# Tokens put by expert into tiles of one expert each, and the logarithm squared on ScalarE

### What is the reference?

```python
# 4096 tokens of 128; H = 16 heads of D = 8; 16 sequences of 256
def attn(x):
    spike = sigmoid(x @ Wimp.T + bimp) > spike_threshold
    alpha = sigmoid(x @ Walpha.T + balpha)                  # one per token and head
    q, k, v = split(x @ Wqkv.T + bqkv)
    euclid = q @ k.T / sqrt(D)
    inner = ...                                             # Lorentz product of the mapped q, k
    dist = arccosh(maximum(-inner, 1.0 + 1e-06))
    scores = (1 - alpha) * euclid + alpha * (-(dist * dist) / curv_k)
    y = (softmax(causal(scores)) * spike) @ v
    return y @ Wout.T + bout

def ffn(x):                                                 # 8 experts, W1[e] is 128 x 512
    e = argmax(softmax(x @ Wr.T))                           # one expert for each token
    inter = gelu(x @ W1[e] + b1[e])
    y = inter @ Wo + bo + x
    return layernorm(y, 1e-12) * gamma + beta

x = x + layernorm(attn(layernorm(x)))
x = x + layernorm(ffn(layernorm(x)))
```

### Which lines change?

In the attention, ScalarE squares the logarithm in place. VectorE's `mix` then does, for each head, one operation that multiplies by the head's factor and adds the scores from the bank; after the last of them one reduction over the chunk of 1024 columns gives its 4 or 8 row maxima. TensorE takes a bank back after the per-head operations, ahead of the reduction.

In the feed-forward part all 4096 tokens are normalised, and routed, first. The position of each token is counted so that each expert's tokens fill whole tiles of 128; 32 indirect DMAs of GpSimd write rows of 264 values (normalised token, residual, token number) to a buffer in HBM, which a DMA has filled with zeros at the kernel's start. Then 40 tiles (32 + 8, some partly or wholly empty) are read back in 10 groups of 4. An indirect DMA fetches the 256 KB of weights of each tile's expert, and the up-products are float32 matmuls with one expert only. The bias is added by VectorE, and an indirect DMA of each tile stores the result at its tokens' rows. Inverse roots are powers on GpSimd. The core of the diff, in the order of the file (in the parts for the expert stage the removed lines are left out):

```diff
+            rows_v = rows_d.rearrange("(j p) n -> p j n", p=P)
+            sp.wait_ge(zrow_ok, 2)
+            sp.dma_start(rows_v, zrow.unsqueeze(1).broadcast_to([P, SL, RW])).then_inc(xs_zero, 16)
...
+            sp.wait_ge(put_ok, 16 * NT)
+            sp.wait_ge(t_ps, NB * HALVES)
+            for g in range(TG):
+                if g >= XR:
+                    sp.wait_ge(out_ok[g - XR], 16 * G4)
+                sp.dma_start(xs[:, g % XR, :, :], rows_v[:, g * G4:(g + 1) * G4, :]).then_inc(xs_in[g], 16)
+            for g in range(TG):
...
+            def put(i):
+                at = bass.IndirectOffsetOnAxis(ap=posu[:, i:i + 1], axis=0)
+                nc.gpsimd.indirect_dma_start(out=rows_d, out_offset=at, in_=comb[:, i, :],
+                                             in_offset=None).then_inc(put_ok, 16)
+            def weights(j):
+                at = bass.IndirectOffsetOnAxis(ap=widx[:, j:j + 1], axis=0)
+                nc.gpsimd.indirect_dma_start(out=wbuf[:, j % WR, :], out_offset=None, in_=w1r,
+                                             in_offset=at).then_inc(w_in[j % WR], 16)
+            def send(g):
+                pool.wait_ge(fin_ok, g + 1)
+                for k in range(G4):
+                    at = bass.IndirectOffsetOnAxis(ap=xs[:, g % XR, k, 2 * C:2 * C + 1].bitcast(U32), axis=0)
+                    nc.gpsimd.indirect_dma_start(out=out, out_offset=at, in_=yw[:, g % YR, k, :], in_offset=None,
+                                                 bounds_check=N - 1, oob_is_err=False).then_inc(out_ok[g], 16)
+            def invert(v, given, count, done):
+                pool.wait_ge(given, count)
+                nc.gpsimd.tensor_tensor(v, v, power[:, 0:v.shape[1]], ALU.pow).then_inc(done, 1)
...
+            pool.wait_ge(xs_zero, 16)
+            pool.wait_ge(hs_ok, NG)
+            pool.wait_ge(x1_ok, NG)
+            pool.wait_ge(pos_ok, 1)
+            for i in range(NT):
+                put(i)
+            pool.wait_ge(own_ok, 2)
+            for j in range(WR):
+                weights(j)
+            for g in range(TG + 1):
+                for half in range(2):
+                    for j in range((g + 2) * G4 + 2 * half, (g + 2) * G4 + 2 * half + 2):
+                        if j < SL:
+                            pool.wait_ge(up_ps, j - WR + 1)
+                            weights(j)
+                    if g > 0 and half == 0:
+                        invert(grs[:, (g - 1) * G4:g * G4], sv1_ok, g, sr1_ok)
+                if g >= 2:
+                    send(g - 2)
+                if g > 0:
+                    invert(grs[:, (g - 1) * G4:g * G4], sv2_ok, g, sr2_ok)
+            send(TG - 1)
...
                     if used == "floor":
                         pe.wait_ge(w_ok, at * NC_ + n + 1)
                     else:
-                        pe.wait_ge(sc_ok, (at - 1) * NC_ + n + 1)
+                        pe.wait_ge(x_ok, (at - 1) * NC_ + n + 1)
...
+            def turn_slots(g):
+                pe.wait_ge(xs_in[g], 16)
+                reuse(pe, xt_ok, g - 1)
                 for k in range(G4):
+                    last = nc.tensor.transpose(tra[g % 2][:, k * P:(k + 1) * P], xs[:, g % XR, k, 0:C], ident[:, :])
+                last.then_inc(xt_ps, 1)
+            def up(j):
+                g, k = divmod(j, G4)
+                pe.wait_ge(xt_ok, g + 1)
+                pe.wait_ge(w_in[j % WR], 16 * (j // WR + 1))
+                reuse(pe, pre_ok, j - G4 + 1)
                 for f in range(FC):
+                    last = nc.tensor.matmul(pre_bank[j % G4][:, f * P:(f + 1) * P], wbuf[:, j % WR, f * P:(f + 1) * P],
+                                            xst[:, g % 2, k * P:(k + 1) * P], start=True, stop=True)
+                last.then_inc(up_ps, 1)
+            def down(j):
+                g, k = divmod(j, G4)
+                if k == 0:
+                    reuse(pe, yf_ok, g - 1)
+                y = y_bank[g % 2][:, k * C:(k + 1) * C]
+                nc.tensor.matmul(y, onesb, bo3, start=True, stop=False)
+                pe.wait_ge(gel_ok, j + 1)
+                for f in range(FC):
+                    last = nc.tensor.matmul(y, gel[:, j % GR, f, :], wos[:, f, :], start=False, stop=(f == FC - 1))
                 last.then_inc(dn_ps, 1)
+            pe.wait_ge(bt_ok, 1)
+            turn_slots(0)
+            up(0)
+            up(1)
+            for j in range(SL):
+                if j % G4 == 1 and j // G4 + 1 < TG:
+                    turn_slots(j // G4 + 1)
+                if j + 2 < SL:
+                    up(j + 2)
+                down(j)
...
+            def square(s, par, c):
+                act.wait_ge(l_ok, s * NC_ + c + 1)
+                nc.scalar.activation(za[:, par, c, :], za[:, par, c, :], ACT.Square).then_inc(sq_ok, 1)
...
                     if has_prev and c < 5:
                         evac_max(s - 1, c + 1)
+                    if work:
+                        square(s, par, c)
                     if has_prev and c < 5:
...
+            for g in range(TG + 1):
+                work, prev = g < TG, 0 < g
+                if work:
+                    gelu(g * G4)
+                if g >= 2:
+                    norm_y(g - 2, st2_ok, nm2_ok)
+                if work:
+                    gelu(g * G4 + 1)
+                    if g + 1 < TG:
+                        evac_slots(g + 1)
+                    gelu(g * G4 + 2)
+                if prev:
+                    norm_y(g - 1, st1_ok, nm1_ok)
+                if work:
+                    gelu(g * G4 + 3)
+            norm_y(TG - 1, st2_ok, nm2_ok)
...
             def mix(b, par, c, bank2):
-                tt = CHUNKS[c][0]
-                dve.wait_ge(l_ok, b * NC_ + c + 1)
+                tt, rows, quads = CHUNKS[c]
+                dve.wait_ge(sq_ok, b * NC_ + c + 1)
                 dve.wait_ge(v_ok, 2 * b + 1)
-                for h, col, width in heads_of(c):
-                    v = za[:, par, c, col:col + width]
-                    last = V.scalar_tensor_tensor(v, v, acb[:, par, tt * H + h:tt * H + h + 1], v, ALU.mult, ALU.mult)
-                last.then_inc(x_ok, 1)
-                dve.wait_ge(x_ok, b * NC_ + c + 1)
+                dve.sem_inc(seen)
                 dve.wait_ge(e_ps, b * NC_ + c + 1)
                 dve.sem_inc(seen)
                 for h, col, width in heads_of(c):
                     v = za[:, par, c, col:col + width]
-                    last = V.tensor_tensor_reduce(out=v, in0=bank2[:, col:col + width], in1=v, scale=1.0,
-                                                  scalar=-3.0e38, op0=ALU.add, op1=ALU.max,
-                                                  accum_out=mxs[:, par, tt * H + h:tt * H + h + 1])
-                last.then_inc(sc_ok, 1)
+                    last = V.scalar_tensor_tensor(v, v, acb[:, par, tt * H + h:tt * H + h + 1],
+                                                  bank2[:, col:col + width], ALU.mult, ALU.add)
+                last.then_inc(x_ok, 1)
+                dve.wait_ge(x_ok, b * NC_ + c + 1)
+                m = mxs[:, par, tt * H:(tt + 1) * H].rearrange("p (g r) -> p r g", r=4)
+                m = m[:, rows[0]:rows[0] + 2, quads[0]:quads[0] + len(quads)]
+                V.tensor_reduce(m, za[:, par, c, :].rearrange("p (r g w) -> p r g w", r=2, g=len(quads)), AX,
+                                ALU.max).then_inc(sc_ok, 1)
...
+            for first, end in ((0, 3), (3, 6), (6, 8)):
+                for n in range(first, end):
+                    measure(n)
+                dve.wait_ge(nrm_p, end)
+                link_c(scales(first, end, LN_EPS))
+                for n in range(first, end):
+                    scale_h(n)
...
+            link_r(V.tensor_copy(runs[:, :, 0:NT], by_expert(count)))
+            link_r(V.tensor_reduce(total, runs[:, :, 0:NT], AX, ALU.add))
+            link_r(V.tensor_tensor(more, total.unsqueeze(2).broadcast_to([P, NE, NT]),
+                                   step_at.unsqueeze(1).broadcast_to([P, NE, NT]), ALU.is_gt))
+            link_r(V.tensor_reduce(tiles, more, AX, ALU.add))
+            link_r(V.scalar_tensor_tensor(runs[:, :, NT], tiles, float(P), total, ALU.mult, ALU.subtract))
+            flat = runs.rearrange("p e t -> p (e t)")
+            link_r(V.tensor_tensor_scan(ends.rearrange("p e t -> p (e t)"), flat, flat, 0.0, ALU.add, ALU.bypass))
+            link_r(V.tensor_tensor(eq, ends[:, :, 0:NT].rearrange("p e t -> p t e"), before, ALU.add))
+            link_r(V.tensor_tensor(eq, eq, ohb, ALU.mult))
+            link_r(V.tensor_reduce(pos, eq, AX, ALU.add))
+            V.tensor_copy(posu, pos).then_inc(pos_ok, 1)
...
+            def bias(j):
+                dve.wait_ge(up_ps, j + 1)
+                if j >= GR:
+                    dve.wait_ge(dn_ps, j - GR + 1)
+                V.tensor_tensor(gel[:, j % GR, :, :], pre_bank[j % G4].rearrange("p (k n) -> p k n", k=FC),
```

(244 more changed lines are left out.)

462 lines of the change are left out of this document (154 added, 308 removed).

### What does the profiler show before the change?

One profiled execution on the slowest core, in us unless ns is written; L12 is line 12 of the kernel. 1 busy time (PEld: TensorE's weight loads), 2 busy tenths in 40 slices (PEclk: granted clock), 3 DMA queues, 4 the chain that ended last, 5 costly groups with the idle time before them and its releaser, 6 DMA issues.

```text
span 1033.2 us, 20032 instructions
## 1 busy us (share of the span) xinstructions
PE 781.9 (76%) x6080; PEld 548.2 (53%) x6080; DVE 851.3 (82%) x2481; ACT 615.1 (60%) x907; POOL 426.2 (41%) x821
## 2 busy tenths in 40 slices
PE   2640367887697777877868957979949999999993
PEld 1320145665575655655736736758834555555552
DVE  5798999999799799799799889998655777877763
ACT  4441969678668677767776767785432344434323
POOL 2340556856655846747648548524350000000000
PEclk9775569898888988968978879889977999999997
DMA  3040021111311121112111111204200000000000
GB/s 98 0 79 3 0 42 22 31 34 21 43 20 21 22 41 21 22 20 41 21 21 28 34 21 21 41 1 123 68 1 1 1 11 11 11 0 10 11 11 20
DMA packets 76902, 26.98 MB, mean 26 GB/s; under 512 B 67472, under 2 KB 74000, under 8 KB 76832
## 3 DMA queue, kind: packets, MB, share of 16 engines
q1 hardware_dynamic: 76832, 26.22, 12.2%
HBM read 7.34 MB, written 2.10 MB: 9 GB/s over the span
## 4 chain that ended last, share of the span: by engine, by line
PE 44%; DVE 35%; issue 10%; ACT 8%; DVEq 1%; DMA 0%; POOL 0%; ACTq 0%; SPq 0%; POOLq 0%
PE score L886 16%; DVE za L1333 12%; PE yps L690 9%; DVE za L1340 7%; DVE zb L1311 5%; PE tra L668 4%; DVE za L1347 3%; PE yps L905 3%; ACT za L1031 3%; PE tra L664 3%; PE score L591 1%; PE score L611 1%; ACT pt L1004 1%; PE tra L868 1%; ACT L1036 1%
## 5 line engine op out<-in xcount | busy, mean ns | idle before, releaser
L1333 DVE SCALAR_TENSOR_TENSOR za<-za,acb 128x256 f32<-128x256 f32 (+1 forms) x512 | 212.1, 478 | 2.3 <-ACT za L997 2.3
L611 PE MATMUL score<-opd 32*128 32x128 f16 (+1 forms) x1024 | 88.6, 278 | 164.6 <-DVE mxs L1340 96.0
L690 PE MATMUL yps<-pt,vone 128*72 128x128 f32 x1536 | 198.4, 285 | 0.0
L690 PEld LDWEIGHTS yps<-pt,vone 128*72 128x72 f32 x1536 | 180.9, 151 | 6.5 <-issue 3.7
L1340 DVE CUSTOM_DVE_ANT_0 za<-score,za 128x256 f32<-128x256 f32 (+1 forms) x512 | 150.4, 353 | 21.9 <-DVE za L1333 19.5
L886 PE MATMUL score<-big 128*128 128x512 f16 x512 | 154.2, 383 | 0.0
L611 PEld LDWEIGHTS score<-opd 32*128 32x128 f16 x1024 | 32.2, 99 | 220.3 <-DVE mxs L1340 109.5
L1311 DVE TENSOR_SCALAR zb<-score 128x1024 f32<-128x1024 f32 x96 | 113.1, 1217 | 29.7 <-issue 26.0
L668 PE MATMUL tra<-ident,za 128*128 128x128 f32 x768 | 135.9, 307 | 0.0
L512 POOL CAST mterm<-mxs 128x4 bf16<-128x4 f32 (+1 forms) x96 | 48.1, 502 | 194.7 <-DVE mxs L1340 184.4
L1031 ACT ACTIVATE za<-zb 128x1024 f32<-128x1024 f32 x96 | 100.4, 1046 | 40.0 <-DVE zb L1311 39.9
(11 more groups left out here) (184 smaller groups left out, 1243.5 us busy)
## 6 DMA issues: line engine op xcount, KB each, us to landing
big<-in_w SPq DMA_DIRECT2D x1, 2048.0 KB
out_x<-za SPq DMA_DIRECT2D x8, 256.0 KB, 2.3
xin<-in_x SPq DMA_DIRECT2D x1, 512.0 KB, 4.8
opd<-stk SPq DMA_TRANSPOSE x32, 4.3
big<-in_wo SPq DMA_DIRECT2D x1, 256.0 KB
za<-in_w_all SPq DMA_DIRECT2D x1, 200.5 KB, 4.8
za<-in_b_all SPq DMA_DIRECT2D x1, 200.5 KB, 5.4
big<-in_wout SPq DMA_DIRECT2D x1, 64.0 KB
```

The lines of the kernel that those rows point to most:

```text
L611: last = nc.tensor.matmul(bank2[:, col:col + width], opd[32 * r:32 * r + 32, par, kind, 0, tt, g, :], opd[32 * r:32 * r + 32, par, kind, 1 ...
L690: last = nc.tensor.matmul(yps[0:YW, col:col + P], vflat[:, par, t, first:first + YW], pt[:, k % 4, n * P:(n + 1) * P], start=(k == 0 and n ...
L1333: last = V.scalar_tensor_tensor(v, v, acb[:, par, tt * H + h:tt * H + h + 1], v, ALU.mult, ALU.mult)
```

### What were the times without the change?

| stretch, us | what runs | PE | DVE | ACT | POOL |
|---|---|---|---|---|---|
| whole span | | 781.9 | 851.3 | 615.1 | 426.2 |
| 300 to 400 | attention | 78.41 | 90.10 | 71.54 | 64.92 |
| 735 to 760 | last attention work, projections | 22.76 | 13.95 | 8.63 | 18.49 |
| 760 to 792 | first group fed, first expert products | 17.74 | 19.33 | 11.97 | 3.13 |
| 792 to 825 | expert group | 32.76 | 22.12 | 9.51 | 0.61 |
| 1000 to 1033 | last group and its normalisations | 16.32 | 15.97 | 10.49 | 0.00 |

### Did it help?

Change in run time: +2.5%.

The changed kernel took 1061.7 us (median of 4 runs, 1061.05 to 1064.54), the one before 1036.17 us in the same series: a ratio of 1.0249 with a 95% interval of 1.0216 to 1.0282. It is slower by 25.5 us. The profiled execution has a span of 1059.4 us.

The account below looks back on a forecast made before the run. The prediction took VectorE to set the attention's pace, with ScalarE the next limit, and TensorE the expert stage's: 1036 - 20 - 50 = 966 us, rounded up to 970 for unpriced transfers, 8 chances in 10 between 925 and 1020 us.

Parts of the forecast that it names:

- The step that failed first: Attention: 96 squares at 1.06 us, 101 us, raise ScalarE from 77 to about 93% busy, making it the next limit.
- 20 us of the 35: Attention: VectorE's second pass shrinks from 150 to about 115 us; 20 us of that was credited to the kernel time.
- at worst nothing: Attention: the lower bound put on the credited gain of 20 us, so no loss was allowed for.
- The reduction of 1024 columns: Attention, VectorE: one reduction replaces the maxima, at 1.2 us if it costs what the 1024-column clamp costs.
- The per-head products: Attention, VectorE: the products, 212 us before, stay and also take the add, with no saving credited.
- Expert stage: Feed-forward part: from 276 us to a sum of 226 us, 50 us less.
- The indirect writes: Ahead of the expert groups: 32 writes by GpSimd, estimated at 1.2 us each with no row pricing them, 38 us.
- the first reads: Expert stage, ahead of the groups: 8 us.
- The serial part: Ahead of the expert groups: normalising, routing and counting all tokens, overlapping nothing, about 38 us.
- Ten groups and the drain: Expert stage: ten groups at a period of 12 to 13 us, 130 us, then 12 us of drain.
- TensorE's matmuls: Expert stage: 40 tiles of 128 tokens, each with ten matmuls of the 278 ns kind, 2.9 us.
- The rival: Expert stage: 112 indirect GpSimd transfers at 2.5 us each add about 120 us, ending near 1085 us; slower given 0.09.

### Why was the prediction wrong?

The prediction said 970 us (925 to 1020), 66 us faster than the kernel before; it took 1061.7 us, 25.5 us slower.

**Main cause.** The squares of the logarithm add 101.5 us to ScalarE, and in this attention ScalarE and TensorE set the step between them: ScalarE takes roots, logarithms and exponentials in program order, and TensorE waits for the exponentials with its transposes and value products. With the attention's change alone the kernel took 1071.7 us, against 1036.6 before; with the new VectorE work but no squares it took 997.2 us. The squares thus cost 74.5 us, more than everything that the change gains. The chain of waits agrees: between 300 and 500 us VectorE and GpSimd held 106 of its 200 us in the kernel before, and nothing with the attention's change alone or in the full kernel.

**The step that failed first** is the one on ScalarE, busy 77 of 100 us: "it rises to about 93% and becomes the next limit ... I credit 20 us of the 35, at worst nothing". It took ScalarE's idle 23 of 100 us as room for the 101 us of squares. ScalarE reached only 85 of 100, but its idle time is mostly waits for TensorE's turned maxima and value products in one half of a step, in the middle of a loop between the two. A square put between the copied maxima and the exponentials holds TensorE up: it waited 1.81 us there in one step, and 0.73 us with the square moved behind the exponentials (26.9 and 10.4 us over the whole kernel), which took the kernel to 1051.6 us, 20.1 us less. The place of the squares is thus 20 of their 74.5 us. For the other 54 us the chain, which holds only ScalarE and TensorE there too, points at ScalarE's 6.3 us more work in a step; no run took that apart further. "At worst nothing" had no ground: work moved to an engine in a loop can cost more than it frees elsewhere.

**The two halves did not add.** VectorE's relief alone gave 39.4 us, the squares alone (with the old VectorE work) cost 22.1 us, and together they cost 35.1 us, where the sum is a gain of 17.3. The 39.4 us exist only while VectorE holds up the step. Once the squares made the loop of ScalarE and TensorE the longer one, VectorE only finished earlier; its waits for TensorE's scores rose to some 149 us in the full kernel. That turns the gain into nothing. A further 13 us went below nothing (1071.7 against 1058.7 us), and the trace has a place for them. TensorE gets its banks back sooner (no run took this release alone), and at the turn of a step it stands idle for 4.5 us, where with the squares and the old VectorE work it is 1.8 us on average and 2.7 us in every other step. Behind the gap its granted clock is 0.5, 1.2 of 2.4 GHz, and the turns and sixteen value products there, on the path of the step, take 5.3 us on average instead of 4.3. With 17 otherwise useless matmuls in that gap they take 3.5 us and the kernel took 1055.5 us, 16.3 us less, which bears the reading out. The Trainium skill, TensorE: Matmul & The Clock Gate, Part 1: The HAM clock gate, says that TensorE's clock drops to half once it has been idle and comes back after sustained work. The granted clock of 0.50 behind such a gap and of 1.00 some 6 us later agrees. How long the half clock lasts is not told by the gap: behind one and the same 4.5 us the sixteen products took 3.5 us in five of 14 steps and 1.9 to 2.0 us in nine. That the added matmuls also changed other waits of the step is possible, and was not separated.

**VectorE's work was sized about right, and low.** The reduction of 1024 columns was put at 1.2 us and took 1.22. The per-head products, credited with no saving, went from 478 to 408 ns on average, so that the freed time was 70.7 us, not 35. The mean hides where this comes from. By shape, before and after:

```profile
L1333 DVE SCALAR_TENSOR_TENSOR za<-za,acb 128x128 f32<-128x128 f32 x256 | 104.7, 478 | 2.3 <-ACT za L997 2.3
...
L1445 DVE SCALAR_TENSOR_TENSOR za<-za,acb,score 128x128 f32<-128x128 f32 x256 | 69.0, 343 | 62.8 <-PE score L746 58.5 <-ACT za L1124 4.3
```

Those of 256 columns stayed at 479 and 473 ns. Of the 256 old ones of 128 columns, 173 took 342 ns on average; the 83 that ran beside a GpSimd operation of 256 columns or more took 760 ns on average, and up to 1.24 us. From the timeline of the kernel before:

```profile
202.81 1.17 POOL L478 TENSOR_TENSOR stk<-vec,stk 128x512 f16<-128x512 f32 x1
...
203.11 1.02 DVE L1333 SCALAR_TENSOR_TENSOR za<-za,acb 128x128 f32<-128x128 f32 x1
```

Of the new ones, which take an operand from a bank instead of reading the tile twice, 117 ran beside such an operation and none took over 0.35 us. So 83 x 0.42 = 35 of the 37.6 us saved on the products are collisions with GpSimd that no longer happen. That it is the bank operand which avoids them is the reading; no run changed the operand alone.

**Expert stage: 50 us predicted, 10.9 measured.** The new expert stage with the old attention took 1025.7 us against 1036.6. The indirect writes, put at 1.2 us each with no row behind it, started every 1.27 us, 39.5 us in all against 38; the first reads took 8 us as predicted. Two terms were too small.

- The serial part (normalising and routing all tokens ahead of the writes) took 62 us, not 38. VectorE is busy for 39.6 of them, with 139 operations, and GpSimd's inverse roots stand between them. From the chain of waits, kernel after:

```profile
796.59 4.21 POOL var L658
...
828.52 6.57 issue
```

- Five such inversions took 4.2 + 1.7 + 2.3 + 2.3 + 1.6 = 12 us. The 6.57 us that the chain calls "issue" lie between the fourth and the fifth: GpSimd is idle there, while VectorE normalises 12 tiles (3.17 us) and takes the statistics for the next (1.78 us). TensorE works in this part at a granted clock of 0.56.
- Ten groups and the drain took 142 + 16 = 158 us, not 130 + 12 = 142. The period is GpSimd's, about 14 us: four weight fetches, four stores and two inversions of a group follow each other in its program order. Its timeline:

```profile
941.21 1.49 POOL L644 DMA_INDIRECT za<-in_w,zb  x1 [0.20 <-issue]
944.12 0.96 POOL L644 DMA_INDIRECT za<-in_w,zb  x1 [1.43 <-PE score L1019]
945.39 1.04 POOL L652 DMA_INDIRECT out_x<-zb,za  x1 [0.30 <-issue]
946.74 1.00 POOL L652 DMA_INDIRECT out_x<-zb,za  x1 [0.30 <-issue]
948.04 0.98 POOL L652 DMA_INDIRECT out_x<-zb,za  x1 [0.30 <-issue]
949.33 0.98 POOL L652 DMA_INDIRECT out_x<-zb,za  x1 [0.31 <-issue]
950.33 1.06 POOL L658 TENSOR_TENSOR zb<-zb 128x4 f32<-128x4 f32 x1
951.57 1.02 POOL L644 DMA_INDIRECT za<-in_w,zb  x1 [0.19 <-issue]
952.89 0.98 POOL L644 DMA_INDIRECT za<-in_w,zb  x1 [0.30 <-issue]
954.40 1.04 POOL L658 TENSOR_TENSOR zb<-zb 128x4 f32<-128x4 f32 x1 [0.53 <-DVE zb L1626]
955.63 1.49 POOL L644 DMA_INDIRECT za<-in_w,zb  x1 [0.19 <-issue]
```

From 941.21 to 955.63 GpSimd waits for another engine twice, for 1.43 and 0.53 us. The inversions of four values in a row take 1.05 us each, and VectorE waited 23.8 us for them between 900 and 1010 us. The Trainium skill, DMA: Bandwidth & Descriptors, SWDGE vs HWDGE vs iDMA, says that a core of GpSimd computes the descriptors of every DMA issued there in software. The trace fits that: each held GpSimd for about 1 us. TensorE's matmuls were nearly as sized: the 128-column products took 306 ns, against 278 for the down-products of the kernel before, which the prediction had used. By shape, 900 to 1010 us, in the kernel after:

```profile
L1019 PE MATMUL score<-za 128*128 128x128 f32 x280 | 42.9, 306 | 0.7 <-ACT za L1226 0.7
...
L1032 PE MATMUL yps<-big 128*128 128x128 f32 x136 | 20.8, 301 | 1.6 <-ACT big L1232 1.6
```

That the period is GpSimd's is read from the timeline and the chain; no run took the fetches or the inversions out.

**The rival** that was named for a slower kernel, GpSimd's transfers at 2.5 us each, did not happen. The kernel became slower for a reason that the prediction had bounded by zero.

### What carries over to other kernels?

An engine's idle share is no room for new work when that engine and another wait for each other in a loop: find the place in the step, and count what the new operation delays. A gain on one engine and a cost on another do not add; here -39 and +22 us made +35, so each half is worth measuring alone. The VectorE half by itself took 3.7% off, but with no square at all, and some engine has to do that work. Sorting tokens by expert cut TensorE's work, but replaced it by a serial part of 110 us and a period set by the engine that issues the indirect transfers.

### What did the runs show of the hardware?

- VectorE's operation with both tensors in SBUF and 128 columns took 342 ns, but 760 ns on average, up to 1.24 us, where GpSimd ran an operation of 256 columns or more beside it (173 and 83 of them in the kernel before). With the second tensor in a PSUM bank it took 343 ns in either case, at most 349 (139 and 117 of them in the kernel after). At 256 columns no such difference was seen: 479 and 473 ns on average, at most 507.
- GpSimd's power took 1.05 us on 128x4 values, 1.64 on 128x8, 2.27 on 128x12 and 4.2 on 128x24, so about 0.16 us for each column above 0.4 us.
- An indirect DMA of 128 rows held GpSimd for 0.97 to 1.06 us on average, with 0.3 us between two, whether a row was 512, 1056 or 2048 bytes.
- TensorE's granted clock was 0.50 behind a gap of 2.7 us in one run (432.75 to 435.52 us, with the squares and the old VectorE work), as it was behind one of 4.5 us in another. Gaps of 4.4 to 4.5 us were followed by a half clock over some 6 us in five of 14 steps and close to 3 us in nine.
